# Bank order, engine order and a bias folded into a copy, in an attention kernel with a gated recurrence behind it

### Which function is being tuned?

```python
attn = einsum(weights[..., :-1], v[:, :, :l1]) + weights[..., -1:] * v[:, :, l1:]   # v carries + bv
x1   = x + attn @ Wo + bo
ctx  = causal_ema(x1, tau_ctx)
gated = x1 * sigmoid(concat([x1, ctx]) @ Wg.T + bg)
h1   = gelu(x1 @ Wn1.T + bn1);  mod = 0.5 + sigmoid(h1 @ Wn2.T + bn2)
traces[d] = causal_ema(gated * mod[..., d], tau[d])           # 16 time constants
temporal  = sum_d traces[d] * softmax(blend)[d]
out  = (gelu(x1 @ Wsoma.T + bsoma) * sigmoid(temporal @ Wtemp.T + btemp)) @ Wout.T
result = x1 + layernorm(out) * gamma + beta
```

### What does the change do?

Four things. (1) bv is added in ACT's copy of the transposed attention, in two halves with a signal each; the set-up product and its addition are gone, and the projection's PE loop waits for each half. (2) In the rotation of banks near terms 0 to 3 come ahead of the two far products, and in batch 1 the first output gate comes ahead of the x1 transposes. (3) Batch 0's context gate: its tanh on ACT and its product on DVE come ahead of the modulators, and PE transposes it ahead of batch 1's projection. (4) Batch 1's x1 transposes come behind its output gate on PE, and their addition with beta behind `mixed_of(1)` on DVE.

```diff
-                 ("blend", 0, x_bank[1], (set_up, 0, DVE_NEAR)), ("bias_o", 0, x_bank[0], (set_up, 0, DVE_DONE))]
+                 ("blend", 0, x_bank[1], (set_up, 0, DVE_NEAR))]
...
-            later += [(f"near{n}", near_prod, n + 1) for n in range(2)]
+            later += [(f"near{n}", near_prod, n + 1) for n in range(4)]
             later += [("far0", states_ready, 1), ("far1", states_ready, 2)]
-            later += [(f"near{n}", near_prod, n + 1) for n in range(2, CH)]
+            later += [(f"near{n}", near_prod, n + 1) for n in range(4, CH)]
             later += soma_use if b else []
-            later += [("yt", temporal_ready, 1), ("x1n", x1_beta_ready, 1)]
-            later += [("gate0", gate_t_ready, 1)] if b else [("gate", gate_t_ready, NB)]
+            later += [("yt", temporal_ready, 1)]
+            later += [("gate0", gate_t_ready, 1), ("x1n", x1_beta_ready, 1)] if b else [
+                ("x1n", x1_beta_ready, 1), ("gate", gate_t_ready, NB)]
...
             def attention_out(b):
-                wait(pe, attn_t_ready, b, 1)
-                projected("wo", pe_wo, b, wo, attn_t)
+                pe.wait_ge(loaded_rest, LOADED_REST)
+                dst = bank("wo", b)
+                for e in range(NB):
+                    for k in range(NB):
+                        if e == 0:
+                            wait(pe, attn_t_ready, b, k + 1)
+                        last = mm(dst[:, T * e:T * e + T], wo[:, k, blk(e)], attn_t[:, k, :], start=(k == 0),
+                                  stop=(k == NB - 1))
+                last.then_inc(pe_wo.sem, 1)
...
-                           23: [output_bias], 25: [lambda: attended(0)], 27: [lambda: attention_out(0)],
+                           25: [lambda: attended(0)], 27: [lambda: attention_out(0)],
...
             attended(1)
+            gated_natural(0)
             attention_out(1)
-            gated_natural(0)
...
             from_states(1)
-            x1_natural(1)
             out_rows(0)
             output_gate(1)
+            x1_natural(1)
             out_rows(1)
...
             def attention_t(b):
                 wait(act, pe_at, b, 1)
-                fn(attn_t[:, :, :], halves(bank_of["at", b]), ACT.Copy).then_inc(attn_t_ready.sem, 1)
+                for e in range(NB):
+                    fn(attn_t[:, e, :], halves(bank_of["at", b])[:, e, :], ACT.Identity, bias=col("bv", e))\
+                        .then_inc(attn_t_ready.sem, 1)
...
             hidden(0)
+            gate(gate_g, "wg", pe_wg, gate_g_ready, 0, 0)
             modulators(0)
             attention_t(1)
-            gate(gate_g, "wg", pe_wg, gate_g_ready, 0, 0)
...
-                                                  bias_o[:, c:c + 1], xt[b][:, c, :], ALU.add, ALU.add)
+                                                  col("bo", c), xt[b][:, c, :], ALU.add, ALU.add)
...
-            dve.wait_ge(set_pe, 2)
             dve.wait_ge(loaded_rest, LOADED_REST)
-            step(v.tensor_tensor(bias_o[:, :], bank_of["bias_o", 0][:, 0:NB], cols[:, COLS["bo"]:COLS["bo"] + 2],
-                                 ALU.add))
...
+            gated_of(0)
             modulators(0)
-            gated_of(0)
             first_residual(1)
...
             mixed_of(0)
-            second_residual(1)
             averages(1)
             centre(0)
             mixed_of(1)
+            second_residual(1)
             normed(0)
```

More of the change, by code:

```diff
@@ L43 @@
 NPARTS = 3
-DVE_TAUS, DVE_LOG, DVE_SOFT, DVE_EXP, DVE_BLEND, DVE_NEAR, DVE_DONE = 2, 3, 8, 10, 15, 16, 18
+DVE_TAUS, DVE_LOG, DVE_SOFT, DVE_EXP, DVE_BLEND, DVE_NEAR, DVE_DONE = 2, 3, 8, 10, 15, 16, 17
 ACT_EXP = 7
@@ L85, in pair @@
             return [sem(f"{name}{b}") for b in range(B)]
-        counts = {"pe_max": H, "pe_top": 2, "pe_score": H, "pe_av": 4, "pe_on": 2, "pe_near": CH, "pe_far": 2, "pe_out": 2, "top_t_ready": 2, "probs_ready": H, "o_ready": 2, "max_ready": H, "top_chain": 12, "num_chain": 5, "mod_chain": 3, "near_prod": CH, "states_ready": 2, "norm_chain": 7, "pe_gate": NB, "gate_t_ready": NB, "mixed_ready": NB, "result_ready": NB, "near_added": CH - 1, "pe_q": NB, "pe_k": NB,
+        counts = {"pe_max": H, "pe_top": 2, "pe_score": H, "pe_av": 4, "pe_on": 2, "pe_near": CH, "pe_far": 2, "pe_out": 2, "top_t_ready": 2, "probs_ready": H, "o_ready": 2, "max_ready": H, "top_chain": 12, "num_chain": 5, "mod_chain": 3, "near_prod": CH, "states_ready": 2, "norm_chain": 7, "pe_gate": NB, "gate_t_ready": NB, "mixed_ready": NB, "result_ready": NB, "near_added": CH - 1, "attn_t_ready": NB, "pe_q": NB, "pe_k": NB,
                   "q_high": NB, "k_high": NB, "q_res_made": NB, "k_res_made": NB}
@@ L112, in build @@
         head_of = sb("head_of", [P, H // NB])
-        bias_q, bias_kp, bias_ks, bias_o = (sb(n, [P, NB]) for n in ("bias_q", "bias_kp", "bias_ks", "bias_o"))
+        bias_q, bias_kp, bias_ks = (sb(n, [P, NB]) for n in ("bias_q", "bias_kp", "bias_ks"))
         half_b = sb("half_b", [P, 5])
@@ L254, in build @@
                  ("top1", 1, x_bank[0], (top_t_ready, 1, 2)),
-                 ("blend", 0, x_bank[1], (set_up, 0, DVE_NEAR)), ("bias_o", 0, x_bank[0], (set_up, 0, DVE_DONE))]
+                 ("blend", 0, x_bank[1], (set_up, 0, DVE_NEAR))]
         for b, four in ((0, m_bank + x_bank[::-1]), (1, s_bank + o_bank)):
-            later = [("on0", num_chain, 2), ("on1", num_chain, 4), ("at", attn_t_ready, 1), ("wo", x1_ready, 1),
+            later = [("on0", num_chain, 2), ("on1", num_chain, 4), ("at", attn_t_ready, NB), ("wo", x1_ready, 1),
                      ("h1", hid_ready, 1)]
@@ L627, in blend_rows @@
                 last.then_inc(set_pe, 1)
[L629 to L634, removed]
             pe.wait_ge(set_dve, 1)
```

### Where does the old version spend its time?

The page is one execution under the profiler, slowest core; times in us unless marked ns, Lnnn a source line. Parts: engine busy times, 40 slices in busy tenths (PEclk is TensorE's granted clock), DMA queues, the critical chain, the costliest instruction groups (busy, mean ns, idle before and its releaser), DMA issues.

```text
span 114.8 us, 1968 instructions; the slowest of 8 cores (113.8 to 114.8 us)
## 1 busy us (share of the span) xinstructions
PE 99.7 (87%) x687; PEld 70.5 (61%) x687; DVE 81.6 (71%) x189; ACT 52.9 (46%) x106; POOL 46.0 (40%) x66
## 2 busy tenths in 40 slices
PE   4958798979799697999999999979999999799820
PEld 2315776667488364444386566857778988699610
DVE  2476888799997964979279891638986277637981
ACT  4936659724236827677677545265121222020300
POOL 6568874277300300000098800035565918450220
PEclk9999999999999999999999999999999999999996
DMA  4798479969823800000000000000000000000022
GB/s 36 135 318 251 58 202 241 223 237 204 218 60 131 241 0 7 0 4 6 0 4 0 0 6 0 0 0 0 0 3 0 0 9 0 0 0 0 0 91 91
DMA packets 7190, 7.96 MB, mean 69 GB/s; under 512 B 1557, under 2 KB 5415, under 8 KB 7181
## 3 DMA queue, kind: packets, MB, share of 16 engines
q1 hardware_dynamic: 6721, 7.35, 25.8%
q0 software_dynamic: 352, 0.45, 1.8%
q10 hardware_dynamic: 108, 0.05, 0.2%
HBM read 4.04 MB, written 0.52 MB: 40 GB/s over the span
## 4 chain that ended last, share of the span: by engine, by line
PE 39%; DVE 25%; issue 11%; DMA 8%; ACT 6%; POOL 5%; POOLq 1%; SPq 1%; DVEq 0%
DVE row_max L1011 6%; PE o_bank L506 6%; PE x_bank L380 5%; DMA x2t<-in_x2t 5%; PE s_bank L493 4%; PE o_bank L380 4%; POOL qk_room L1400 4%; DMA q_stack<-top_t 4%; PE m_bank L551 3%; PE m_bank L473 2%; DVE x_bits L955 2%; PE x_bank L389 2%; DVE qf L1069 2%; ACT probs L793 2%; PE s_bank L380 2%
## 5 line engine op out<-in xcount | busy, mean ns | idle before, releaser
L1011 DVE TENSOR_REDUCE row_max<-m_bank 128x2 f32<-128x512 f32 x32 | 21.0, 688 | 4.5 <-PE m_bank L473 4.1
L793 ACT ACTIVATE probs<-s_bank 128x512 f32<-128x512 f32 x29 | 16.9, 599 | 6.9 <-PE s_bank L493 6.0
L473 PE MATMUL m_bank<-k_stack,q_stack 97*128 97x256 bf16 x64 | 12.4, 275 | 1.5 <-DVE row_max L1011 1.4
L493 PE MATMUL s_bank<-q_stack,k_stack 100*128 100x256 bf16 x58 | 10.8, 276 | 1.4 <-ACT probs L793 1.0
L506 PE MATMUL o_bank<-probs,v_ones 128*32 128x256 f32 x128 | 10.0, 390 | 0.0
L1391 POOL TENSOR_TENSOR state_in<-far_in,mod_n 128x512 f32<-128x512 f32 (+1 forms) x4 | 4.6, 1166 | 10.9 <-DVE mod_n L1083 10.9
L418 PE MATMUL o_bank<-warm 128*128 128x512 bf16 x17 | 6.7, 567 | 2.6 <-DVE warm L1177 1.4
L1400 POOL TENSOR_TENSOR qk_room<-qk_room 128x448 f32<-128x448 f32 (+2 forms) x6 | 5.6, 934 | 7.1 <-DVE qk_room L1112 6.9
L493 PEld LDWEIGHTS s_bank<-q_stack,k_stack 100*128 100x128 bf16 x58 | 4.1, 99 | 6.6 <-ACT probs L793 3.0
L1409 POOL TENSOR_SCALAR soma_room<-blend,pow_col 128x256 f32<-128x256 f32 x2 | 0.9, 477 | 17.9 <-DVE blend L1240 17.9
L473 PEld LDWEIGHTS m_bank<-k_stack,q_stack 97*128 97x128 bf16 x64 | 4.9, 99 | 4.7 <-DVE row_max L1011 3.3
(11 more groups left out here) (290 smaller groups left out, 276.6 us busy)
## 6 DMA issues: line engine op xcount, KB each, us to landing
q_stack<-qk_room SPq DMA_DIRECT2D x12, 128.0 KB, 3.7
k_stack<-qk_room SPq DMA_DIRECT2D x9, 128.0 KB, 2.7
x2t<-in_x2t SPq DMA_DIRECT2D x2, 258.0 KB, 6.2
xt<-in_xt SPq DMA_DIRECT2D x2, 258.0 KB, 6.8
wg<-in_wg SPq DMA_DIRECT2D x1, 512.0 KB
out<-result SPq DMA_DIRECT2D x4, 128.0 KB, 1.8
k_stack<-qk_room POOLq DMA_DIRECT2D x3, 128.0 KB, 4.0
soma_room<-in_wq SPq DMA_DIRECT2D x1, 256.0 KB, 5.0
```

Source lines behind the costliest of these rows:

```text
L473: last = mm(dst[:, T * t:T * t + T], q_stack[b][rows, slot(h), blk(t)], k_stack[b][rows, slot(h), :], start=True, stop=True)
L493: last = mm(dst[:, T * k:T * k + T], k_stack[b][rows, slot(h), blk(k)], q_stack[b][rows, slot(h), :], start=True, stop=True)
L793: fn(probs[:, h % 8, :, :], halves(bank_of[f"a{h}", b]), ACT.Exp, scale=SCALE).then_inc(probs_ready.sem, 1)
L1011: v.reduce_max(row_max[b][:, :, h], halves(bank_of[f"m{h}", b]), AX.X).then_inc(max_ready.sem, 1)
```

### What were the times without the change?

| what | before |
|---|---|
| median of 3 runs | 116.71 us (116.43 to 119.3) |
| profiled execution: its time / span of its slowest core | 116.6 us / 114.8 us |
| spans of the 8 cores | 113.8 to 114.8 us |
| granted TensorE clock of the cores, mean | 0.989 to 1.0 |
| busy PE / DVE / ACT / POOL | 99.7 / 81.6 / 52.9 / 46.0 us |

### What was expected?

Behind the score phase one chain alternating between PE (busiest), DVE and POOL bounds the kernel, closed by DVE and output DMA. Sum 0.1 + 0.4 + 0.5 - 0.4 = 0.6 us and a little more: 116.0 us, range 115.2 to 116.7.

### Faster or slower?

New time over old: 0.9939, so faster.

| what | before | after |
|---|---|---|
| median of 7 runs each | 116.47 us | 115.84 us |
| ratio after / before, 95% interval | | 0.9939 [0.9918, 0.996] |
| profiled execution: time / span of its slowest core | 116.6 / 114.8 us | 115.71 / 113.9 us |
| spans of the 8 cores | 113.8 to 114.8 us | 113.0 to 113.9 us |
| busy PE / DVE / ACT / POOL | 99.7 / 81.6 / 52.9 / 46.0 us | 97.9 / 80.1 / 53.0 / 45.8 us |

The medians hold a few disturbed runs on either side; the ratio leaves them out.

What follows compares the result with a forecast made beforehand.

Steps and rivals of the forecast that it cites:

- The output bias's products: Ahead of batch 0's attention: the small products leave PE, which already waited 0.54 us for DVE's division; gain 0.
- The context gate ahead: Batch 1's projection: four transposes of gated fill PE's 0.69 us wait for the attention copy; projection and DVE gain 0.1 us.
- the split: ScalarE's copy of the transposed attention in two halves: lengthens ScalarE's work a little, where it is not the bound.
- The bank order: Batch 1's near terms 4 and 5 lose their 0.61 us wait; soma product still waits for term 4's bank; gain 0.4 us.
- The x1 transposes behind the gate: Batch 1's x1 transposes leave the place ahead of the first output rows on PE; gain some 0.5 of their 0.61 us.
- The beta addition: DVE's 0.69 us addition now precedes batch 0's result and the last statistics; less 0.29 us idle, 0.4 us comes back.

### Why was the prediction right, and which terms of its sum were not?

The prediction was 116.0 us, 0.6 us or so less than before (116.71 us then, from three runs); measured were 115.84 us against 116.47, a ratio of 0.9939 [0.9918, 0.996]. The main cause of the gain: PE runs in a fixed order at the end of the kernel, and two things that stood in that order ahead of its critical products no longer do, a wait for a bank (0.35 us) and batch 1's x1 transposes (0.41 us, of which 0.13 us comes back). They are read in the stretch from batch 0's attention transposes to the second of the last statistics (those of batch 1's normalisation): 49.27 us before, 48.61 after, and the same within 0.03 us on all eight cores of an execution. With the old bank order put back into the changed kernel the stretch was 0.35 us longer. With batch 1's x1 transposes and beta addition back in their old place, the last mixed product (gate times soma) came 0.41 us later and the end of the stretch 0.27. Those two parts alone, put into the kernel before, gave 48.68 us, that is 0.59 of the 0.66 us.

- *The output bias's products are worth nothing, because PE waits for DVE's division behind them.* Right: without them PE's weight loads wait 0.71 us there in place of 0.54, and the transposes start when the division ends. From ACT's first exponentials of the scores to these transposes it was 24.99 us before and 24.96 with the bias and the context gate changed alone, both means over the 8 cores: 0.03 us.
- *The context gate ahead: 0.1 us, as the transposes of gated fill a wait of 0.69 us ahead of batch 1's projection, which then starts earlier.* The size came near, but this step failed, so that was luck. The transposes did fill the wait, which fell to 0.22 us, but what is left of it is a wait for ACT's copy of the attention, and that copy starts 15.71 us into the stretch with the change and without. The projection starts 0.04 us earlier (16.33 against 16.37) because the copy now comes in two halves and PE begins ahead of the end of the second; the prediction had counted the split only as more work for ACT. The residual behind the projection comes 0.07 us earlier, and the stretch with the bias and the gate changed alone was 0.06 shorter (49.21 us). That the split, and not the gate, brought it is read from these rows; no run has one without the other. DVE does gated early now, but it then waits 1.99 us for the projection where it waited 0.36: the work left the busy place and its room stayed empty, since the near products stand behind the first residual in DVE's order.
- *The bank order: 0.4 us, as near terms 4 and 5 of batch 1 no longer wait 0.61 us for the blended states, while the soma product still waits for term 4's DVE product.* Right: 0.35 us, though only term 5 had waited (term 4 ran at 97.89 us, term 5 at 99.02). With the old order alone put back the wait of 0.61 us returned and the stretch was 48.96 us. In the changed kernel the soma product starts at 99.09 us, when term 4's DVE product has ended (98.63 + 0.41 = 99.04); before, it started 0.42 us behind that product's end (99.29 and 99.71). PE does not pass over a product that must wait, so a wait for term 5's bank also held the soma product, whose own bank is another. The Trainium skill says the same of PE's products, "TensorE: Matmul & The Clock Gate", under "The mechanism": matrix products start and end strictly in program order. The trace agrees: the soma product starts behind the last near term in both kernels (99.71 behind 99.49 before, 99.09 behind 98.77 after).
- *The x1 transposes behind the gate: 0.5 us of their 0.61.* A little too much: the gate product and the last mixed product come 0.41 us earlier than with the transposes back in their old place. The four transposes, 0.61 us as a row, hold PE up for less than that: before, the next product started 0.45 us behind their start (103.25 and 103.70), as the rows of successive PE products overlap.
- *The beta addition gives 0.4 us back ahead of the last statistics.* This is the term that was mis-sized: the end saw 0.13 us of it. The prediction took the whole row of 0.69 us and took off the 0.29 us that DVE had waited. But rows on DVE overlap too. The next DVE instruction starts 0.60 us after the addition does (107.21 and 107.81). And with the addition left out the wait of 0.29 us made the first statistics start 1.17 us behind batch 0's result (107.21 and 108.38), where 0.79 is enough when nothing is waited for (107.81 and 108.60), so the wait was worth 0.38 us. That leaves 0.60 - 0.38 = 0.22 us at the first statistics (1.73 us behind the mixed product, 1.51 with the addition left out). And the second statistics, which the end depends on, had been waiting as well, for the second output rows: they start 0.34 us behind the first now, 0.43 when PE's output was the limit.

That the sum came so near is in part luck: three gains were put 0.18 us too high together (0.1, 0.4 and 0.5 for 0.06, 0.35 and 0.41) and the loss 0.27 too high (0.4 for 0.13), so that 0.6 us stands beside the 0.66 of the stretch. What the times say of the single parts is not settled: the kernel with the old bank order put back, longer in the stretch by 0.35 us, took 115.54 us, as its cores reached the attention transposes earlier, with the same instructions up to there; the lead was there within the first 10 us of the span. Differences of 0.3% between these kernels can be read from the stretch, not from the times.

### What carries over to other kernels?

Where an engine works through a fixed list, look for the instruction in it that waits for somebody or is needed late, and move that behind what is needed early; taking work out ahead of a wait buys nothing (the bias products: some 0.03 us). Bank rotations are such lists too: give the bank whose reader is late to the result that is made late. A step moved into the tail of another engine costs its start-to-start time less the wait that was there, that wait taken from start to start as well, counted up to the last result that the end depends on. Parts of 0.3% are weighed between two fixed events in the traces, where all cores agree, rather than by times that scatter as much; what happens ahead of the first event then has to be looked at by itself.

### What did the runs show of the hardware that was not expected?

The product that makes gated (two inputs from SBUF, 128x512) took 0.96 us in its old place and 0.69 in the new one. In the old place it ran beside POOL's multiplications for the states, and these took 2.64 us in the kernel before and 2.19 after; with the bank order and the x1 work changed alone, so with the gate in its old place, both long values were there too, 0.96 and 2.63 us, and with the bias and the gate changed alone both short ones, 0.68 and 2.19 us. The lines of the kernel before:

```profile
76.50 2.64 POOL L1391 TENSOR_TENSOR state_in<-far_in,mod_n 128x512 f32<-128x512 f32 x2 [10.92 <-DVE mod_n L1083]
77.60 0.96 DVE L1094 SCALAR_TENSOR_TENSOR kf<-qf,x1t 128x512 f32<-128x512 f32 x1 [0.72 <-ACT qf L840]
```

and of the changed kernel:

```profile
74.28 0.69 DVE L1097 SCALAR_TENSOR_TENSOR kf<-qf,x1t 128x512 f32<-128x512 f32 x1
...
76.32 2.19 POOL L1391 TENSOR_TENSOR state_in<-far_in,mod_n 128x512 f32<-128x512 f32 x2 [10.92 <-DVE mod_n L1086]
```

Each lost time to the other: 0.27 us on DVE, some 0.45 on POOL. The Trainium skill, "SBUF — State Buffer", section "Who interferes with whom", says that a VectorE instruction with two inputs from SBUF contends with a GpSimd instruction that reads SBUF, and these rows agree. Here it was worth little: DVE only waited longer for the projection.
